# Moving the early adjacency loads and scans, the bias fold and the Newton roots of a graph attention layer

### Which function is being tuned?

```python
mask = adj + eye(n)                       # n = 2048 nodes, adj about 4 ones in a row
q, k, v = h @ Wq.T + bq, h @ Wk.T + bk, h @ Wv.T + bv   # 8 heads of 32
scores = where(mask == 0, -1e9, q.k / sqrt(32))
ctx = softmax(scores) @ v
h1 = layer_norm(h + ctx @ Wo.T + bo, ln1_g, ln1_b)
ff = relu(h1 @ W1.T + b1) @ W2.T + b2     # 256 -> 1024 -> 256
out = layer_norm(h1 + ff, ln2_g, ln2_b)
```

### Which lines change?

- Adjacency tile 5 is asked for right behind tile 4; tiles 5 to 8 lose the waits between their pieces, and W1 and W2 come in two transfers each, in place of four with waits between them. In their place stand waits for a whole tile or weight (`landed`).
- Scan 2 moves from behind K|V copy 11 to behind the last one, so that scans 2 to 5 stand there. The checks of tiles 2 to 4 follow q copies 2, 6 and 10.
- TensorE folds b2 behind the projection of tile 0.
- In steps 12 and on, VectorE's `roots` stand behind `weights`.
- The scan of the extra tile is masked at step 12 and searched at step 13.
- The bias of K and V is asked for ahead of the small biases.

```diff
-EARLY_SCANS = {3: 0, 7: 1, 11: 2}
+EARLY_SCANS = {3: 0, 7: 1}
...
+            def landed(t):
+                sp.wait_ge(adj_in[t % ADJ_RING], 16 * PIECES * (t // ADJ_RING + 1))
+
-            def load_adj(t, paced=False):
+            def load_adj(t):
...
                 for c in range(PIECES):
                     cols = bass.ts(c, N // PIECES)
-                    if paced and c >= 2:
-                        sp.wait_ge(adj_in[r][c % 2], 16 * (PIECES // 2 * (t // ADJ_RING) + c // 2))
...
             load_adj(4)
+            load_adj(5)
             for r in range(TABLE_PARTS):
                 sp.wait_ge(table_written[r], 16 * T // TABLE_PARTS)
-            load_adj(5, paced=True)
-            for c in range(4):
-                if c >= 2:
-                    sp.wait_ge(w1_in[c % 2], 16 * (c // 2 + 1 - c % 2))
-                sp.dma_start(w1[:, c // 2, bass.ts(c % 2, FF // 2)],
...
-            load_adj(6, paced=True)
...
+            for c in range(2):
+                sp.dma_start(w1[:, :, bass.ts(c, FF // 2)],
+                             w_1.rearrange("(k p) n -> p k n", p=P)[:, :, bass.ts(c, FF // 2)]).then_inc(w1_in, 16)
+            landed(5)
+            load_adj(6)
+            sp.wait_ge(w1_in, 48)
+            for c in range(2):
+                sp.dma_start(w2[:, bass.ts(c, FB // 2)],
...
+            landed(6)
+            load_adj(7)
...
+            sp.wait_ge(w2_in, 64)
+            load_adj(8)
...
                 if p == 0:
-                    pe.wait_ge(w1_in[0], 48)
-                    pe.wait_ge(w1_in[1], 32)
-                    fold_b2()
                     pe.wait_ge(wo_sums_ready, 1)
                 if p < ITEMS:
                     project(p)
+                if p == 0:
+                    pe.wait_ge(w1_in, 48)
+                    fold_b2()
...
             for t in range(T):
                 q_copy(t)
-                if t in (3, 7):
-                    check(3 if t == 3 else 4)
+                if t % 4 == 2 and t < 14:
+                    check(2 + t // 4)
...
-            scan(3)
-            scan(4)
+            scan(2)
...
-            scan(5)
+            for t in range(3, EARLY):
+                scan(t)
             masks(0, 0, EARLY)
...
-                if j > POOL_ROOTS and j != LONG:
-                    roots(j)
                 if now:
                     sums(j)
                     inverse(j)
                     weights(j)
+                if j > POOL_ROOTS and j != LONG:
+                    roots(j)
+                if now:
                     weigh(j)
...
                 elif j == LONG - 4:
-                    scan_long()
+                    mask_rest()
+                elif j == LONG - 3:
+                    find_rest()
                     mask_long()
```

More of the change, by code:

```diff
@@ L207, in build @@
         wo_in = sem("wo_in")
-        w1_in = [sem(f"w1_in{c}") for c in range(2)]
-        w2_in = [sem(f"w2_in{c}") for c in range(2)]
+        w1_in = sem("w1_in")
+        w2_in = sem("w2_in")
         xt_in = [sem(f"xt_in{i}") for i in range(len(XT_GROUPS))]
-        adj_in = [[sem(f"adj_in{i}_{c}") for c in range(2)] for i in range(ADJ_RING)]
+        adj_in = [sem(f"adj_in{i}") for i in range(ADJ_RING)]
         table_written = [sem(f"table_written{i}") for i in range(TABLE_PARTS)]
@@ L364, in load_adj @@
                     cols = bass.ts(c, N // PIECES)
-                    if paced and c >= 2:
-                        sp.wait_ge(adj_in[r][c % 2], 16 * (PIECES // 2 * (t // ADJ_RING) + c // 2))
-                    sp.dma_start(adj_ring[:, r, cols], adj[bass.ts(t, P), cols]).then_inc(adj_in[r][c % 2], 16)
+                    sp.dma_start(adj_ring[:, r, cols], adj[bass.ts(t, P), cols]).then_inc(adj_in[r], 16)
             def load_self(t):
@@ L397, in _ @@
             sp.dma_start(wo[:, :, 0:D], w_o.rearrange("(k p) n -> p k n", p=P)).then_inc(wo_in, 16)
-            sp.dma_start(b1[:], b_1).then_inc(w1_in[0], 16)
+            sp.dma_start(b1[:], b_1).then_inc(w1_in, 16)
             load_adj(4)
+            load_adj(5)
             for r in range(TABLE_PARTS):
                 sp.wait_ge(table_written[r], 16 * T // TABLE_PARTS)
-            load_adj(5, paced=True)
-            for c in range(4):
-                if c >= 2:
-                    sp.wait_ge(w1_in[c % 2], 16 * (c // 2 + 1 - c % 2))
-                sp.dma_start(w1[:, c // 2, bass.ts(c % 2, FF // 2)],
-                             w_1.rearrange("(k p) n -> p k n", p=P)[:, c // 2, bass.ts(c % 2, FF // 2)]).then_inc(w1_in[c % 2], 16)
-            load_adj(6, paced=True)
[L409 to L413, removed]
+            for c in range(2):
[6 more added lines that the diff above has]
+                sp.dma_start(w2[:, bass.ts(c, FB // 2)],
+                             w_2.rearrange("(k p) n -> p k n", p=P)[:, bass.ts(c, FB // 2)]).then_inc(w2_in, 16)
+            landed(6)
+            load_adj(7)
             for r in range(2):
-                sp.dma_start(ln2[:, r], ln_rows[2 + r:3 + r, :].to_broadcast([P, D])).then_inc(w2_in[r], 16)
-            load_adj(7, paced=True)
-            load_adj(8, paced=True)
+                sp.dma_start(ln2[:, r], ln_rows[2 + r:3 + r, :].to_broadcast([P, D])).then_inc(w2_in, 16)
+            sp.wait_ge(w2_in, 64)
+            load_adj(8)
             for j in range(ITEMS + 3):
@@ L781, in _ @@
                     if p == 1:
-                        for c in range(2):
-                            pe.wait_ge(w2_in[c], 48)
+                        pe.wait_ge(w2_in, 64)
                     second_layer(p - 1)
@@ L864, in _ @@
             act.dma_start(xt[:, first:end].rearrange("p t k n -> p t (k n)"), x_t[first:end].rearrange("t p n -> p t n")).then_inc(xt_in[0], 16)
+            act.dma_start(kv_bias[:], bias_row[:, 0:2 * D].to_broadcast([P, 2 * D])).then_inc(kv_bias_in, 16)
             act.wait_ge(bias_zeroed, 1)
@@ L867, in _ @@
                 act.dma_start(b_raw[32 * r:32 * r + 1, :], bias_row[:, 2 * D:2 * D + BIAS]).then_inc(biases_in, 16)
-            act.dma_start(kv_bias[:], bias_row[:, 0:2 * D].to_broadcast([P, 2 * D])).then_inc(kv_bias_in, 16)
             def check(t):
                 r = t % ADJ_RING
-                for c in range(2):
-                    act.wait_ge(adj_in[r][c], 16 * PIECES // 2 * (t // ADJ_RING + 1))
+                act.wait_ge(adj_in[r], 16 * PIECES * (t // ADJ_RING + 1))
                 if t == 0:
@@ L1129, in scan @@
                     wait_alone(dve, pool_consts, 2)
-                for c in range(2):
-                    wait_alone(dve, adj_in[r][c], 16 * PIECES // 2 * (t // ADJ_RING + 1))
+                wait_alone(dve, adj_in[r], 16 * PIECES * (t // ADJ_RING + 1))
                 v.max_index(idx[:, t], needles[:], adj_ring[:, r]).then_inc(scanned, 1)
@@ L1322, in mark_places, with mask_rest @@
                                 place_code[:].unsqueeze(2).to_broadcast([P, T, P]), ALU.is_equal).then_inc(onehot_ready, 1)
-            def scan_long():
+            def mask_rest():
                 dve.wait_ge(long_adj_in, 16)
@@ L1329, in scan_long, with find_rest @@
                                        op0=ALU.is_lt, op1=ALU.mult).then_inc(long_step, 1)
+            def find_rest():
                 wait_alone(dve, long_step, 7)
```

### Where does the old version spend its time?

One profiled execution on the slowest core, in us unless ns is written; L12 is line 12 of the kernel. 1 busy time (PEld: TensorE's weight loads), 2 busy tenths in 40 slices (PEclk: granted clock), 3 DMA queues, 4 the chain that ended last, 5 costly groups with the idle time before them and its releaser, 6 DMA issues.

```text
span 320.6 us, 4740 instructions
## 1 busy us (share of the span) xinstructions
PE 254.8 (79%) x1508; PEld 216.6 (68%) x1508; DVE 219.5 (68%) x294; ACT 162.3 (51%) x478; POOL 168.0 (52%) x192
## 2 busy tenths in 40 slices
PE   8999984039699998999968989949502899999690
PEld 6444663039489898898858979948401799989580
DVE  0576808194879999999999996889073077786201
ACT  1132484420547875976785756633011567563531
POOL 6920077763576787778757887877776000000001
PEclk9999999555599999999999999996975999999786
DMA  6999677788874677668625345564450000000000
GB/s 220 357 398 403 229 236 238 247 267 247 269 251 144 217 251 205 189 236 257 186 57 156 86 134 144 144 229 126 128 151 15 20 16 2 16 3 16 18 18 16
DMA packets 31560, 52.45 MB, mean 164 GB/s; under 512 B 7017, under 2 KB 12909, under 8 KB 31419
## 3 DMA queue, kind: packets, MB, share of 16 engines
q1 hardware_dynamic: 18328, 27.54, 27.2%
q0 software_dynamic: 10480, 19.86, 20.4%
q10 hardware_dynamic: 2726, 4.73, 3.9%
HBM read 60.70 MB, written 6.42 MB: 209 GB/s over the span
## 4 chain that ended last, share of the span: by engine, by line
PE 42%; DVE 21%; issue 15%; another core or an unknown queue 10%; ACT 6%; DMA 4%; SPq 1%; POOL 0%; POOLq 0%; DVEq 0%; ACTq 0%
PE psum L694 10%; PE psum L680 9%; PE psum L613 9%; PE psum L662 6%; DVE idx L1132 6%; DVE prod L1204 5%; DVE pv L1260 3%; PE psum L670 3%; DMA adj_ring<-in_adj_dram 3%; DVE sc L1215 2%; PE psum L636 2%; ACT hid L927 2%; PE psum L602 1%; DMA kv_table<-gath 1%
## 5 line engine op out<-in xcount | busy, mean ns | idle before, releaser
L490 POOL DMA_INDIRECT gath<-kv_table,idx x112 | 115.8, 1034 | 60.7 <-issue 32.9
L694 PE MATMUL psum<-w,hid 128*128 128x256 f32 x272 | 66.7, 398 | 25.1 <-issue 15.9
L694 PEld LDWEIGHTS psum<-w,hid 128*128 128x128 f32 x272 | 52.2, 198 | 35.1 <-issue 16.4
L680 PE MATMUL psum<-h_t,w 128*128 128x128 f32 x544 | 69.7, 282 | 1.4 <-ACT h_t L1003 1.4
L680 PEld LDWEIGHTS psum<-h_t,w 128*128 128x128 f32 x544 | 67.3, 198 | 2.8 <-ACT h_t L1003 1.9
L927 ACT ACTIVATE hid<-psum,b_fold 128x128 f32<-128x128 f32 x136 | 38.3, 375 | 35.4 <-remote 23.6
L662 PE MATMUL psum<-eye,pv 128*128 128x128 f32 x288 | 38.6, 293 | 16.4 <-DVE pv L1260 15.8
L662 PEld LDWEIGHTS psum<-eye,pv 128*128 128x128 f32 x288 | 35.6, 153 | 18.2 <-DVE pv L1260 12.9
L878 ACT ACTIVATE squares<-adj_ring,minus_half 128x2048 f16<-128x2048 int32 x16 | 31.9, 1995 | 26.8 <-DVE gath L1124 22.1
L1215 DVE TENSOR_REDUCE sc<-prod 128x64 f32<-128x2048 f32 x17 | 38.9, 2286 | 0.6
L1260 DVE TENSOR_TENSOR pv<-gath,psum 128x2048 f32<-128x2048 f32 x16 | 36.6, 2288 | 1.6
(11 more groups left out here) (150 smaller groups left out, 302.8 us busy)
## 6 DMA issues: line engine op xcount, KB each, us to landing
adj_ring<-in_adj_dram SPq DMA_DIRECT2D x64, 256.0 KB
kv_table<-gath ACTq DMA_DIRECT2D x16, 256.0 KB, 6.0
gath<-kv_table SPq DMA_DIRECT2D x13, 256.0 KB
w<-in_w_dram SPq DMA_DIRECT2D x8, 256.0 KB
out_dram<-outs SPq DMA_DIRECT2D x16, 128.0 KB
gath<-kv_table,idx POOLq DMA_INDIRECT x112
xt<-in_x_t_dram SPq DMA_DIRECT2D x3, 512.0 KB, 8.5
wkvq<-in_w_kvq_dram SPq DMA_DIRECT2D x3, 256.0 KB, 3.5
```

The lines of the kernel that those rows point to most:

```text
L490: pool.indirect_dma_start(dst, None, table, bass.IndirectOffsetOnAxis(ap=ids, axis=0), bounds_check=N - 1, oob_is_err=False).then_inc(done ...
L680: last = mm(bank[FF1_BANK + f // HALF_FB][:, bass.ts(f % HALF_FB, P)], w1[:, k, bass.ts(f, P)], h1_t[:, k], start=f % HALF_FB == 0 and k = ...
L694: last = mm(dst, hid[:, f], w2[:, f], start=False, stop=f == FB - 1, skip_group_check=True)
```

### How fast was the old version?

| what | value |
|---|---|
| time, median of 3 runs | 323.61 us (322.76 to 324.68) |
| profiled execution, its own time | 322.47 us |
| its span | 320.6 us |
| busy: TensorE / VectorE / ScalarE / GpSimd | 254.8 / 219.5 / 162.3 / 168.0 us |
| chain that ended last, by engine | PE 42%, DVE 21%, issue 15%, another core or an unknown queue 10%, ACT 6%, DMA 4% |

### What happened to the run time?

The edit saved 3.1% of the run time.

| | kernel before | changed kernel |
|---|---|---|
| median of 10 runs, same chip | 323.81 us (321.52 to 325.69) | 319.15 us (312.49 to 322.71) |
| ratio to the kernel before | | 0.969, 95% interval 0.9634 to 0.9746 |
| profiled execution, its own time | 322.47 us | 318.62 us |

The kernel became faster. The medians differ by 4.66 us.

What follows compares the result with a forecast made beforehand. VectorE was taken to set the pace at the loop's entry, VectorE and then TensorE to bind the loop. Gains of 6.7 and 3.7 us, 10.4 in all, less 1 us for contention, gave 314 us, 307 to 321 in 8 cases of 10.

Steps and rivals of the forecast that it cites:

- Scans 5 and 6 no longer wait, and tile 0, held by ScalarE's exponentials, is weighed at 60.5 us: Loop entry: idle of 8.74 and 6.02 us on VectorE goes; weighing of tile 0 starts 6.7 us earlier than 67.19 us.
- Another 3.7 us from the fold behind the projection, so that VectorE comes to the products of tile 2 at about 75.5 us: From weighing tile 0 to the products of tile 2: about 15 us in place of 18.7, 3.7 us more gained.
- The loop should keep the lead, being bound by VectorE and TensorE: Steady loop behind the entry: bound by VectorE and then TensorE, it should keep the 10.4 us lead.
- fold 6.6 us, then products: Before the products of tile 2: VectorE still reads the fold, counted at 6.6 us after the projection's 1.9 us.
- ScalarE's late waits have no visible cause and are carried over unchanged: ScalarE near 246 us: waits, 11.77 us the longest, without a cause seen, assumed to stay as they were.
- 1 us for contention with the table and the gathers: Entry: 1 us taken off the gain for transfers now running beside the table's stores and the gathers.
- The other side, 328 us, from a delayed table and growing waits: Unpaced loads delay table and first gathers, ScalarE's unexplained waits grow: about 328 us; chance of slower 0.10.
- Roots and the split long scan worth nothing: Roots and split long scan: they only reorder work, worth 0.
- 314 us: Whole kernel: predicted time, 307 to 321 us in 8 cases of 10; chance of faster by over 0.5% 0.79.
- the sum: Whole kernel: gains of 6.7 and 3.7 us, 10.4 us in all, less 1 us, leading to 314 us.

Runs made afterwards that it cites:

- without the late part: The change with pauses in GpSimd's gathers, but roots ahead of the sums and long scan masked and searched at step 12, as before: 295.64 us, ratio 0.8931.

### Why was the prediction right in its first half and wrong in its second?

**The main cause of the measured outcome.** The change brings the entry into the loop forward, the weighing of tile 0 by 5.56 us and that of tile 1 by 9.57 us, because the adjacency tiles of scans 6 and 7 are there when VectorE comes (6.02 and 4.39 us of waiting before, none after) and the fold no longer stands ahead of tile 0's projection. But there TensorE's results reach ScalarE and VectorE many microseconds late while GpSimd issues gathers one behind the other, and that takes 8.45 of the 9.57 us back by tile 2 in the traced execution; it ended 3.85 us ahead, and the median of ten runs 4.66 us (319.15 against 323.81 us). That the late results come of the unbroken rows of gathers was shown by pauses of 1.1 us behind every three or four of them: 295.60 us in place of 322.76 in the same group of timings, and ScalarE's waits of unknown release down from 53.3 to 6.8 us. The transfers were not it: with the pauses they moved 254 GB/s in place of 260, and in the kernel before ScalarE stood 11.77 us in front of a result that was over, although the transfers fell to 23 GB/s and then 1 meanwhile.

- *Scans 5 and 6 no longer wait, and tile 0, held by ScalarE's exponentials, is weighed at 60.5 us*: nearly right in size, and not for the reason given. Both waits (8.74 and 6.02 us) are gone and the weighing started at 61.63 us. But the first wait was worth nothing, since VectorE then waited 6.76 us for the first gathers and began step 0 at 52.04 us (51.97 before); and the weighing was held by scan 6 on VectorE, which ended at 60.93 us, not by the exponentials, which were over at 58.94. That the size came out is in part luck.
- *Another 3.7 us from the fold behind the projection, so that VectorE comes to the products of tile 2 at about 75.5 us*: right as far as the engines' own work goes. The fold was over on TensorE at 75.07 us and VectorE was free at 76.35 us. The fold by itself, with all else as before, was worth 1.90 us at the weighing of tile 1 and nothing measurable at the end (326.57 us, ratio 0.9908 to 1.005 to the kernel before).
- *The loop should keep the lead, being bound by VectorE and TensorE*: this step failed. The term "fold 6.6 us, then products" counted the fold's time on TensorE and put the handoff to VectorE at nothing. VectorE could read the fold only at 86.55 us, 11.48 us after TensorE's rows end it and 2 us after GpSimd's last gather of that stretch had ended. The lead of 9.57 us became 1.12 us one step later.
- *ScalarE's late waits have no visible cause and are carried over unchanged*: this was the mistake behind it. They are of one kind with the wait at the entry: the same pauses removed both. In the kernel before, GpSimd stood idle for 7.60 us just when tile 0's projection was handed on; the change pulled that handoff forward, into gathers that still run. Moving work made the waits move and grow: 36.0 us on ScalarE before, 42.6 us after with VectorE's 10.21 us besides.
- *1 us for contention with the table and the gathers*: the first gather went from 40.11 to 40.65 us, and tile 0 was weighed 1.1 us later than forecast, so the term was about the right size. The traffic was not the danger: with adjacency tiles 9 to 15 asked for up to two steps later, 60 to 75 us moved 217 GB/s in place of 285, and ScalarE still waited 12.50 us for the slot sum.
- *The other side, 328 us, from a delayed table and growing waits*: half of it came true, the waits grew and the table hardly moved.
- *Roots and the split long scan worth nothing*: no run shows a gain. With the pauses the change took 295.64 us without them and 298.32 us with them.
- *314 us*: the range held the median. The four executions at 312.4 to 315.1 us did come out where the sum had put them; no trace of one was taken, so it is only argued, not shown, that results arrived in better time in these. In a later timing, beside the kernel before, the change was 1.2% faster (ratio 0.9812 to 0.9941), so the 3.1% of the first timing is not a fixed worth.

With the pauses the change had no lead left over the kernel before: 298.32 us against 296.61 with the same pauses, and 295.64 us without the late part. There the norm of tile 0 waits for a root that GpSimd makes behind 25 gathers and six pauses (78.54 us in the kernel before, 79.60 us in the change); without pauses the change's roots came at 74.61 us. So the pauses take away the late results and at the entry the lead with them, and what the change is worth with results on time otherwise was not measured.

What stays open: what in TensorE's path is held while the gathers are issued. In the traced execution results were read 9.45 and 11.48 us after TensorE's rows end, and some of TensorE's own products started late with no wait to show for it. A row of gathers does not hold every result: in the same execution the slot sum of tile 0 was read 0.42 us after its end with 20 gathers of the row behind it, where another execution of the same kernel took 8.06 us. Nor is the end of the row needed: with the later adjacency tiles the sum was read between two gathers of it. The Trainium skill, "Perfetto Trace Analysis", section "Tensor Engine Instruction (MATMUL, LD_WEIGHTS)", says that the end of a matmul in a trace is estimated, and that the acknowledgement from PSUM and the semaphore behind it are not part of it. That agrees with rows that have the fold end at 75.07 us and its reader start at 86.55 us; no run here shows which of these steps is the late one.

### What carries over to other kernels?

Before an early stage is pulled forward, look at what else runs at the time to which it moves, and follow the lead to the next thing that binds: here first the handoffs into a row of gathers, then, once pauses are put in, a root behind those gathers and pauses. Waits of unknown release on readers of TensorE's results, while GpSimd issues one indirect transfer behind the other, are a cost to be tested and not a constant to be carried over: short pauses behind every three or four gathers are a few lines. They were worth 27.16 us to this change (medians) and about 10% to the kernel before it (ratio 0.8921 to 0.9059), far more than the change itself. They are not free where a result of GpSimd stands behind them: six of them put its first roots off by 5 us.

### What did the hardware show that was not expected?

- A row of gathers from GpSimd, one every 1.31 us, goes with late results of TensorE: a slot sum over at 66.74 us was copied at 74.80, 1.13 us after the last gather of the row; with a pause behind every three or four gathers it was over at 68.00 us and copied at 68.03. In the kernels with pauses no wait of unknown release was longer than 2.1 us behind groups of three or four; by a row of six one of 4.0 to 4.8 us was left. Whether it is the number in a row, the share of time or the number still under way that counts was not tried.
- The gathers need not move much data for it: in the kernel before, products over by 230.58 us were read at 246.06, inside a row of 33 gathers and after 11.77 us of waiting, though the transfers had fallen to 23 GB/s (240 to 244 us) and then 1 GB/s.
- The engines touched take no part in issuing the gathers. The Trainium skill, "SBUF — State Buffer", section "Who interferes with whom", says that only the port pair shared by VectorE and GpSimd contends and that "PE and ACT never wait on anyone". The measurement decides for the outcome: beside GpSimd's gathers ScalarE and VectorE stood 8.06 to 11.77 us in front of results that were over by TensorE's rows, at the places named here. The page speaks of SBUF ports, and no run here shows that a port is what held them.
- A pause that adds 0.8 us to GpSimd's row each time (15 of them) made the kernel 27.16 us shorter, at 254 GB/s in place of 260 in the stretch where the first seven of them stand.
